# Relational sums: GpSimd waits for two gathers of the last group in place of three

### Which function is being tuned?

```python
def _rgcn_conv(x, src, dst, edge_type, edge_weight, W, root, bias):
    xj = x[src]
    m = jnp.zeros((xj.shape[0], W.shape[2]), dtype=x.dtype)
    for r in range(W.shape[0]):
        mask = (edge_type == r).astype(x.dtype)[:, None]
        m = m + mask * (xj @ W[r])
    m = m * edge_weight[:, None]
    out = jax.ops.segment_sum(m, dst, num_segments=x.shape[0])
    return out + x @ root + bias
...
h = jax.nn.relu(_rgcn_conv(x, src, dst, edge_type, ew, W1, root1, b1))
h = _rgcn_conv(h, src, dst, edge_type, ew, W2, root2, b2)
```

### Which lines change?

A constant `LATE = 2` says how many gathers of a group signal late. The first two gathers of a group of four now signal `landed`, and the third and fourth signal `last_landed`. GpSimd's wait before a new group counts two landings of the last group, and both late landings of the group two back. SyncE's waits count the same landings of a part as before, in other shares.

```diff
-                HEADS_R, TAILS_R = 2 * RP - 2 * RP // GROUP, 2 * RP // GROUP
+                LATE = 2
+                HEADS_R, TAILS_R = 2 * RP - LATE * (2 * RP // GROUP), LATE * (2 * RP // GROUP)
...
-                                        pool.wait_ge(last_landed[turn % 2].sem, last_landed[turn % 2].at(i * (8 * TAILS_R) + 16 * (turn // 2)))
+                                        pool.wait_ge(last_landed[turn % 2].sem, last_landed[turn % 2].at(i * (8 * TAILS_R) + 16 * LATE * (turn // 2)))
...
-                                        pool.wait_ge(landed.sem, landed.at(i * (16 * HEADS_R) + turn * (16 * (GROUP - 1))))
+                                        pool.wait_ge(landed.sem, landed.at(i * (16 * HEADS_R) + turn * (16 * (GROUP - LATE))))
...
-                                        .then_inc((last_landed[turn % 2] if place == GROUP - 1 else landed).sem, 16)
+                                        .then_inc((last_landed[turn % 2] if place >= GROUP - LATE else landed).sem, 16)
...
-                                sp.wait_ge(landed.sem, landed.at(i * (16 * HEADS_R) + (c + 1) * (16 * (GROUP - 1) * OF_PART)))
+                                sp.wait_ge(landed.sem, landed.at(i * (16 * HEADS_R) + (c + 1) * (16 * (GROUP - LATE) * OF_PART)))
...
-                                    sp.wait_ge(sig.sem, sig.at(i * (8 * TAILS_R) + (c + 1) * (8 * OF_PART)))
+                                    sp.wait_ge(sig.sem, sig.at(i * (8 * TAILS_R) + (c + 1) * (8 * LATE * OF_PART)))
```

### Where does the old version spend its time?

How to read it: one execution, slowest core, us unless ns; L and a number is a source line. 1 busy time by engine, 2 the same in 40 slices (tenths; PEclk the granted TensorE clock), 3 DMA queues, 4 the chain that set the end, 5 groups by cost and what they waited for, 6 DMA issues and landing times. The chain is left out here.

```text
span 6857.7 us, 101646 instructions
## 1 busy us (share of the span) xinstructions
PE 3396.5 (50%) x20391; PEld 2705.6 (39%) x20393; DVE 3647.3 (53%) x8382; ACT 2132.9 (31%) x5725; POOL 3630.7 (53%) x3951
## 2 busy tenths in 40 slices
PE   5676666775655556545777512433223343223322
PEld 3566655654544445423333202332223232223222
DVE  5666666666655556576777799223223322223223
ACT  2455555543555555442444327200000020000001
POOL 2555555524655556312666414366666636666664
PEclk7787877777666666666888855756656676665555
DMA  5455445544333333301111100211111121111111
GB/s 181 131 153 152 148 147 153 154 141 124 109 110 110 108 110 111 109 20 61 59 59 59 32 0 0 99 43 45 45 45 45 45 99 44 44 45 44 45 44 50
DMA packets 371162, 569.85 MB, mean 83 GB/s; under 512 B 87174, under 2 KB 247588, under 8 KB 370468
## 3 DMA queue, kind: packets, MB, share of 16 engines
q0 software_dynamic: 140272, 311.94, 16.1%
q1 hardware_dynamic: 230708, 256.19, 11.4%
HBM read 508.98 MB, written 58.86 MB: 83 GB/s over the span
## 5 line engine op out<-in xcount | busy, mean ns | idle before, releaser
L882 POOL DMA_INDIRECT ring<-kv_table,idx x1568 | 1509.8, 963 | 1097.3 <-DMA ring<-kv_table,idx 638.6
L2258 POOL DMA_INDIRECT rows_in<-rel_table,idx x1568 | 1488.4, 949 | 804.6 <-DMA rows_in<-rel_table,idx 408.4
L1441 PE MATMUL ps_s<-rows_in,onehot 128*128 x3520 | 720.0, 388 | 1637.5 <-SPq L2274 1397.2
L1441 PEld LDWEIGHTS ps_s<-rows_in,onehot 128*128 128x128 f32 x3520 | 671.1, 292 | 1686.4 <-issue 1684.3
L1468 DVE TENSOR_TENSOR acc<-acc,ps_s 128x128 f32 x880 | 251.0, 285 | 1442.5 <-PE ps_s L1441 1425.5
L1027 PE MATMUL ps_s<-pv,lent 128*128 128x136 f32 x3520 | 820.9, 386 | 107.3 <-DVE acc L1092 107.1
L1027 PEld LDWEIGHTS ps_s<-pv,lent 128*128 128x128 f32 x3520 | 706.0, 280 | 145.4 <-DVE acc L1092 134.0
L1450 DVE TENSOR_SCALAR onehot<-iota_row,dloc_e,ewn_e 128x128 f32<-128x128 f32 x1772 | 549.0, 359 | 217.9 <-issue 170.8
L1109 DVE TENSOR_TENSOR key<-ps_q,key 128x528 f32<-128x528 f32 x440 | 306.2, 707 | 553.4 <-ACT pv L980 281.6
L979 ACT COPY key<-ring 128x256 f32 x880 | 352.8, 401 | 700.1 <-PE ps_s L1027 375.8
L1891 POOL DMA_INDIRECT from_src<-score_table,idx x432 | 423.8, 981 | 235.9 <-DMA from_src<-score_table,idx 112.9
(11 more groups left out here) (357 smaller groups left out, 4974.4 us busy)
## 6 DMA issues: line engine op xcount, KB each, us to landing
dl_row<-dloc_slots SPq DMA_DIRECT2D x132, 640.0 KB, 3.8
eb<-in_edge_attr SPq DMA_DIRECT2D x440, 128.0 KB
ring<-kv_table,idx POOLq DMA_INDIRECT x1568
rows_in<-rel_table,idx POOLq DMA_INDIRECT x1568
flags<-flag_rows SPq DMA_DIRECT2D x88, 168.0 KB
rel_table<-y_out SPq DMA_DIRECT2D x14, 1024.0 KB, 4.3
lo_row<-lo_rows SPq DMA_DIRECT2D x44, 256.0 KB, 4.0
rel_table<-y_out SPq DMA_DIRECT2D x14, 768.0 KB, 3.5
```

What stands on the lines that cost most here:

```text
L882: pool.indirect_dma_start(ring3[:, s % (2 * RING), :], None, kv_table, bass.IndirectOffsetOnAxis(ap=idx[:, s:s + 1], axis=0))\
L1441: last_mm = pe.matmul(to, one(n, j), ring_rows(places[m], j), start=(j == 0), stop=(j == 1))
L2258: pool.indirect_dma_start(rows3[:, t, :], None, table, bass.IndirectOffsetOnAxis(ap=idx[:, t:t + 1], axis=0))\
```

### How fast was the old version?

| what | before |
|---|---|
| median of 3 runs | 6879.13 us (6872.44 to 6889.9) |
| profiled execution, time / span | 6859.45 us / 6857.7 us |
| GpSimd (POOL) busy | 3630.7 us, 53% |
| VectorE (DVE) busy | 3647.3 us, 53% |
| TensorE (PE) busy | 3396.5 us, 50% |
| gathers of the relational sums | x1568, 1488.4 us busy, 949 ns each |
| idle of GpSimd just before them | 804.6 us |

### What was expected?

GpSimd's gathers were taken to bound both passes of the relational sums. Saving 236 us (295 waits at 0.80 us) and giving back about 10 us at refills led to 6650 us, range 6610 to 6745 us.

### Faster or slower?

Run time went down by 3.4%.

The changed kernel takes 6641.03 us (median of 8 runs, 6625.07 to 6675.6), the kernel before 6876.81 us (8 runs). The ratio is 0.9662, with a 95% interval of 0.9643 to 0.9681: 235.8 us less. The profiled execution took 6646.51 us with a span of 6644.7 us.

A forecast was written before the change was run, and what follows sets the result against it.

The forecast's parts named there:

- GpSimd's gathers set the pace of both passes: Relational sums: TensorE idles 350.9 us of 600 us for landing reports, VectorE follows; group starts cost 408.4 us in 381 waits.
- The awaited landing comes 1.25 us earlier: Ordinary group starts: awaiting the second gather cuts the gap to 0.30 us, saving 0.80 us in each of 295 waits, 236 us.
- a queue that works faster with more in flight: Rival from the follow-up experiments, at GpSimd's gathers: each landing less in the wait is worth the same 236 us again.
- The starts behind an index copy keep their gap: 98 groups beginning with an index copy gain nothing; about 86 of the 381 waits, 0.96 us each, 83 us.
- longer waits at the ring's refills: At refills: about 10 us of the gain given back for longer waits.
- The other side: Group starts: satisfied waits still delay issue, or gathers land later; about 6880 us, or 6900 us; within 0.3% had chance 0.07.

### Why was the prediction right?

The main cause: the first gather of an ordinary group no longer waits for a landing, since the second gather of the last group lands early enough. The idle time before these 294 gathers fell from 326.3 to 92.2 us, 234.1 us beside the 235.8 us by which the median fell (6876.81 to 6641.03 us).

- **GpSimd's gathers set the pace of both passes.** Confirmed: with the gathers themselves as long as before (1489.3 us against 1488.4 us), the idle time before them fell by 238.9 us and the time by nearly as much. With a wait for all four gathers, the time rose by 472.6 us, and the idle time before the gathers stood at 1302.7 us instead of 804.6 us (in its profiled execution, the slowest of six). TensorE and VectorE had room to follow.
- **The awaited landing comes 1.25 us earlier, so the gap falls from 1.10 us to the plain 0.30 us, the idle time between two gathers of one group.** Confirmed, and one interval explains the runs. In the kernel before, the awaited third gather starts 0.94 + 0.30 + 0.94 + 1.09 = 3.27 us ahead of the gather that it releases; with a wait for all four gathers, the fourth starts 0.94 + 2.39 = 3.33 us ahead. So from the start of an awaited gather to the start of the gather that it frees some 3.3 us pass. Without any stop, the next group's first gather starts three gathers after the second one, 3.75 us later (median in the trace of the changed kernel). That is more than 3.3 us: the landing is hidden, with some 0.4 us to spare. Of the third, 2.5 us would have passed, and 0.8 us are left to wait. The trace of the kernel with a wait for all four gathers splits the 3.3 us: the fourth gather lands 2.5 us after its start, and the ordinary start that it frees comes 0.80 us after the landing. If the third gather of the kernel before also landed 2.5 us after its start, which its trace does not tell, it landed about when the next gather was due anyway; the loss was then in the main these 0.80 us.
- **Not every landing less is worth something.** With a wait for the first gather alone, the kernel took 6623.73 us beside 6625.45 us of the changed kernel on the same chip: no difference that can be told. So the gain isn't that of a queue that works faster with more in flight.
- **The starts behind an index copy keep their gap.** Confirmed: 0.96 us each in both kernels, 94.1 and 94.0 us in all. The reason given, the way from the copy to its own gather, was tried by making six of seven copies a group earlier: 68.0 us less on the same chip, and the part's first gather then starts after the plain 0.30 us.
- **About 10 us were to be given back in longer waits at the ring's refills, where an index copy waits until TensorE has used the pairs in its places.** This step missed. The copies' wait for TensorE was 14.8 us before and 14.9 us after. Without that term the sum was 236 us and the time 6643 us from the median of the first three runs; the forecast of 6650 us lay 9 us above the measured median, about the size of this term.
- **The other side: a satisfied wait still holds up the next gather, or gathers get longer.** Neither happened: 0.31 us at an ordinary group start with its waits, 0.30 us at the third and fourth gathers of a group, which have none, and 950 ns a gather against 949 ns.

A gather's bar in the profile is not its transfer: the bar is 0.94 us long, while the traces that tell a landing (a wait for all four gathers, a wait for the first alone, the early copies) put it at 2.5 us after the issue (medians). The Trainium skill says the same of GpSimd's DMAs (Perfetto Trace Analysis, section DMA Instruction — SWDGE (GPSIMD)): the profiler's end is where the last descriptor is written, not where the data have moved. The Trainium skill also puts the price of such a DMA at about 2.0 us and the bytes over 436 GB/s (DMA: Bandwidth & Descriptors, section Anatomy of one DMA — SWDGE (gpsimd) path). For the 64 KB of a gather, 128 rows of 512 bytes, that is an estimate of 2.15 us, somewhat under the 2.5 us of the traces.

### What carries over to other kernels?

Where an issuing engine waits for its own transfers to keep them in bounds, compare two intervals: from the start of the awaited transfer to the start of the one that it frees (3.3 us here, of which 0.80 us lie behind the landing), and the time in which the engine issues what lies between (1.25 us a gather). Ask for the youngest transfer whose landing is hidden by the issue of the others; an older one brings nothing more. What the engine waits for from itself, such as a copy of indices just ahead of its use, is the next cost, and is hidden in the same way, by doing it a few instructions earlier.

### What did the runs show of the hardware that was not expected?

A short copy between two gathers cost GpSimd hardly more than nothing, as long as the next gather didn't need it: 0.21 us of copy and 0.16 us of idle time in place of 0.30 us of idle time. The same copy right ahead of the gather that reads its result held that gather back by 0.96 us after its end. Also, two satisfied waits with their signals ahead of a gather left no trace in the gap: 0.305 us on average at the ordinary group starts with them, in the run that waited for the first gather alone, and 0.305 us at the third place of a group, which has none. And where a gather was stopped by a landing, it did not start at once: with a wait for all four gathers, the ordinary starts came 0.80 us after it.
